# First row maxima in the projection stage, the choice of experts spread over attention

**Trace summary.** The page is one execution under the profiler, slowest core; times in us unless marked ns, Lnnn a source line. Parts: engine busy times, 40 slices in busy tenths (PEclk is TensorE's granted clock), DMA queues, the critical chain, the costliest instruction groups (busy, mean ns, idle before and its releaser), DMA issues. The chain is left out here.

```text
span 2351.4 us, 87002 instructions
## 1 busy us (share of the span) xinstructions
PE 2233.1 (95%) x34337; PEld 1245.8 (53%) x34349; DVE 2040.1 (87%) x5711; ACT 1728.0 (73%) x4127; POOL 975.1 (41%) x1126
## 2 busy tenths in 40 slices
PE   7999994999999999999999999999999998999887
PEld 6777772444444444444444444444444443887665
DVE  7999989899999999999999999999999995574666
ACT  6777772788888888888888888888888887554000
POOL 6999996121232322323223233232332323323666
PEclk9999996899999999999999999999999999999999
DMA  6988985555543343443444434344343432897998
GB/s 208 290 295 299 304 272 195 169 168 195 182 131 121 121 142 104 137 127 118 141 143 134 129 114 138 114 129 135 114 135 118 122 111 73 271 324 242 312 348 280
DMA packets 258536, 423.54 MB, mean 180 GB/s; under 512 B 34256, under 2 KB 168656, under 8 KB 258000
## 3 DMA queue, kind: packets, MB, share of 16 engines
q1 hardware_dynamic: 245840, 384.41, 51.2%
q0 software_dynamic: 12288, 33.57, 4.1%
HBM read 226.50 MB, written 189.79 MB: 177 GB/s over the span
## 5 line engine op out<-in xcount | busy, mean ns | idle before, releaser
L934 DVE CUSTOM_DVE_ANT_0 dump<-ps_rows,mask 128x384 bf16<-128x384 f32 (+7 forms) x2048 | 1462.9, 755 | 107.8 <-issue 94.4
L909 ACT ACTIVATE probs<-ps_cols 128x512 f32<-128x512 f32 (+3 forms) x3072 | 1313.1, 499 | 214.4 <-PE ps_cols L1047 202.1
L1047 PE MATMUL ps_cols<-q_st,k_st 99*32 99x512 bf16 (+3 forms) x12288 | 880.8, 328 | 5.7 <-DMA q_st<-max_T 2.8
L994 PE MATMUL ps_rows<-k_st,q_st 96*32 96x384 bf16 (+3 forms) x12288 | 823.2, 330 | 15.4 <-DVE row_max L934 7.6
L881 POOL TENSOR_SCALAR_AFFINE_SELECT probs<-probs 128x512 f32<-128x512 f32 x512 | 324.8, 634 | 1105.2 <-ACT probs L909 1105.2
L1023 PE MATMUL ps_ctx<-probs,v_st 128*32 128x512 f32 (+3 forms) x6144 | 630.3, 485 | 0.9 <-POOL probs L881 0.8
L1047 PEld LDWEIGHTS ps_cols<-q_st,k_st 99*32 99x32 bf16 x12288 | 316.6, 95 | 402.2 <-ACT probs L909 260.4
L994 PEld LDWEIGHTS ps_rows<-k_st,q_st 96*32 96x32 bf16 x12288 | 280.6, 95 | 376.5 <-DVE row_max L934 282.3
L1023 PEld LDWEIGHTS ps_ctx<-probs,v_st 128*32 128x32 f32 x6144 | 166.1, 110 | 57.7 <-POOL probs L881 2.4
L934 DVE DVE_READ_ACCUMULATOR2_ANT row_max<- 128x1 f32 x2048 | 171.3, 84 | 0.1
L1213 POOL DMA_INDIRECT gate<-g_dram,slot x128 | 127.0, 992 | 60.8 <-issue 32.9
(11 more groups left out here) (115 smaller groups left out, 2203.4 us busy)
## 6 DMA issues: line engine op xcount, KB each, us to landing
parts_dram<-parts SPq DMA_DIRECT2D x64, 768.0 KB, 4.2
q_st<-parts_dram SPq DMA_DIRECT2D x384, 128.0 KB
k_st<-parts_dram SPq DMA_DIRECT2D x384, 128.0 KB
ctx_dram<-ctx_raw SPq DMA_DIRECT2D x128, 256.0 KB, 3.7
xs_dram<-zeros SPq DMA_DIRECT2D x36, 512.0 KB, 4.8
xs_sb<-xs_dram SPq DMA_DIRECT2D x72, 256.0 KB, 5.2
g_dram<-g_sb SPq DMA_DIRECT2D x72, 256.0 KB, 4.4
v_dram<-v_sb SPq DMA_DIRECT2D x32, 544.0 KB, 5.0
```

What stands on the lines that cost most here:

```text
L909: nc.scalar.activation(probs[:, k % PB, h, 0:w], ps_cols[(GH * k + h) % CB][:, 0:w], ACT.Exp).then_inc(exp_done, 1)
L934: nc.vector.tensor_tensor_reduce(out=dump[:, done % 2, 0:n], in0=ps_rows[:, 512 * bank:512 * bank + n], in1=mask[:, S - n:S], scale=1.0, s ...
L994: mm = nc.tensor.matmul(ps_rows[a:a + VW, 512 * (bank + c):512 * (bank + c) + w], q_st[r][0:KS, i // IB, q0 + a:q0 + a + VW], k_st[r][0:KS ...
L1047: mm = nc.tensor.matmul(ps_cols[(GH * k + h) % CB][a:a + VW, 0:w], k_st[r][:, j // IB, k0 + a:k0 + a + VW], q_st[r][:, c, h * 512 + q0 - 5 ...
```

**Starting point.**

| | before |
|---|---|
| median of 3 runs | 2354.95 us (2353.41 to 2357.38) |
| profiled execution | 2353.14 us, span 2351.4 us |
| TensorE matmul busy | 2233.1 us (95%) |
| VectorE busy | 2040.1 us (87%) |
| ScalarE busy | 1728.0 us (73%) |
| GpSimd busy | 975.1 us (41%) |

**Reference program.**

```python
xn = _layernorm(x, axis=-1)
q, k = _apply_rope(split_heads(xn @ W_q)), _apply_rope(split_heads(xn @ W_k))
scores = einsum('bhqd,bhkd->bhqk', q, k)          # causal mask, then softmax(scores / sqrt(16))
s = (attn @ v) @ W_o
logits = einsum('bsd,ed->bse', xn, w_router)
indices = argmax(softmax(logits), axis=-1)        # one expert of 8 for each token
h = where(h >= 0, h, 0.5 * h) ** 2                # h = xn @ w_fc[expert]
g = silu(h @ w_proj[expert])
out = x + s * g
```

**Modification.** The 32 row items of group 0 move from the start of attention to the end of the projection stage, after VectorE's last rotation, with two pairs of PSUM banks in turn. The operations of the choice leave the projection stage; each is put behind a certain row item of attention in VectorE's program, two places or so in each of groups 0 to 8, and its matmuls go into TensorE's program and take one of the four banks of the row scores each. GpSimd waits for the end of the choice before the first scatter. The buffers that both stages use are allocated around both.

```diff
@@ project_phase, tensor
-        pe.wait_ge(route, 6)
-        pe.wait_ge(consts_ready, CONSTS)
-        for e in range(E):
-            mm = nc.tensor.matmul(ps_f[0][:, 2 * e:2 * e + 2], onehot[:, e, :], ones_b[:, 0:2], start=True, stop=True)
-        mm.then_inc(totals_ready, 1)
...
+        def first_row_item(n):
+            i, h = FIRST_ITEMS[n]
+            if n >= 2:
+                pe.wait_ge(rows_done, n - 1)
+            q0 = h * 512 + i * P % 512
+            width = (i + 1) * P
+            for c in range((width + 511) // 512):
+                w = min(512, width - 512 * c)
+                for a in range(0, P, VW):
+                    mm = nc.tensor.matmul(pairs[n % 2][a:a + VW, 512 * c:512 * c + w],
+                                          first_in[0][0:KS, i * P // 512, q0 + a:q0 + a + VW],
+                                          first_in[1][0:KS, c, h * 512:h * 512 + w], start=True, stop=True,
+                                          tile_position=(0, a))
+            mm.then_inc(first_scores, 1)
+
+        pe.wait_ge(first_in[3], LOAD)
+        pe.wait_ge(v_ready, NS)
+        for n in range(len(FIRST_ITEMS)):
+            first_row_item(n)
@@ project_phase, vector
-        choose()
...
+        def first_row_item(n):
+            i, h = FIRST_ITEMS[n]
+            width = (i + 1) * P
+            if n >= 2:
+                dve.wait_ge(rows_done, n - 1)
+            dve.wait_ge(first_scores, n + 1)
+            dve.nop(nofuse=True)
+            at = h * (512 // P) + i % (512 // P)
+            nc.vector.tensor_tensor_reduce(out=dump[:, n % 2, 0:width], in0=pairs[n % 2][:, 0:width],
+                                           in1=mask[:, S - width:S],
+                                           scale=1.0, scalar=LOWEST, op0=ALU.add, op1=ALU.max,
+                                           accum_out=row_max[:, i * P // 512, at:at + 1]).then_inc(rows_done, 1)
@@ attention_phase
+    TOTALS, COUNTS, RANKS = (3, 7), (4, 7), ((5, 7), (5, 23))
+    CHOICES = (TOTALS, COUNTS) + RANKS
+    CHOICE_READ = (7, 9, 15, 16)
+    CHOICE_DONE = 22
...
@@ attention_phase, gpsimd, scatter(n)
             if n == CLEAR_GROUPS:
                 pool.wait_ge(xs_cleared, 16 * CLEARS)
+                pool.wait_ge(route, CHOICE_DONE)
@@ attention_phase, vector
-        for t in range(NI):
-            row_item(0, t, *FIRST_ROWS["row", t][:2])
-            if HALF_ITEMS <= t < HALF_ITEMS + MAX_OPS:
-                split_max(0, 0, t - HALF_ITEMS)
+        def choose(n, t, bank):
+            if (n, t) == (0, 7):
+                nc.vector.tensor_reduce(best[:], logits[:], axis=mybir.AxisListType.X, op=ALU.max).then_inc(route, 1)
+                nc.vector.tensor_scalar_add(ids_low[:], ids_sb[:], -float(E)).then_inc(route, 1)
+            if (n, t) == (0, 23):
+                dve.wait_ge(route, 2)
+                nc.vector.tensor_tensor(is_best[:], logits[:], best[:].unsqueeze(2).broadcast_to((P, SUBS, E)),
+                                        ALU.is_equal).then_inc(route, 1)
...
+            if (n, t) == (8, 3):
+                dve.wait_ge(route, 20)
+                nc.vector.tensor_scalar(block_expert[:], expert[:], float(E - 1), None, ALU.min).then_inc(route, 1)
+                nc.vector.tensor_copy(token_row[:], best[:]).then_inc(route, 1)
+
+        for i in range(MAX_OPS):
+            split_max(0, 0, i)
@@ attention_phase, vector, group(n), after each row item t
+                    bank = PLACES[n]["choice", CHOICES.index((n, t))][1] if (n, t) in CHOICES else None
+                    choose(n, t, bank)
@@ attention_phase, tensor
+        def choice_matmul(which, slot, bank, before):
+            banks_free(before)
+            at = ps_rows[:, 512 * bank:512 * (bank + 1)]
...
-        for t in range(NI):
-            row_item(0, t, *FIRST_ROWS["row", t])
         transpose_max(0, 0, *FIRST_ROWS["max", 0])
         pe.wait_ge(ones_set, 2 * RING - 1)
```

More of the change, by code:

```diff
@@ L96, in first_operands, with first_maxima, choice, sb @@
     return q, k, v, loaded
+def first_maxima(nc, ctx):
+    row_max = ctx.enter_context(nc.sbuf_tensor("row_max", [P, S // 512, GH * 512 // P], F32))
+    dump = ctx.enter_context(nc.sbuf_tensor("dump", [P, 2, S], BF16))
+    rows_done = ctx.enter_context(nc.semaphore("rows_done"))
+    return row_max, dump, rows_done
+def choice(nc, ctx):
+    def sb(name, shape, dt=F32):
+        return ctx.enter_context(nc.sbuf_tensor(name, shape, dt))
+    return (sb("logits", [P, NS, E]), sb("ids_sb", [P, E]), sb("earlier", [P, P], BF16), sb("ones_b", [P, P], BF16),
+            sb("lower_e", [P, E, E]), sb("block_start", [P, B * S // BLK]), sb("block_id", [P, NBLK]))
 def load_operand(sp, i, parts_dram, v_dram, b, r, q, k, v, loaded):
@@ L109, in load_operand, with project_phase @@
         sp.dma_start(v[:, 0:NB * V_ROW].rearrange("p (c n) -> p c n", c=TPB), src).then_inc(loaded, 16)
-def project_phase(nc, ctx, x, w_all, rope, expert_ids, parts_dram, v_dram, xn_dram, tables, first_in, consts):
+def project_phase(nc, ctx, x, w_all, rope, expert_ids, parts_dram, v_dram, xn_dram, first_in, first_max, chosen_from,
+                  consts):
     def sb(name, shape, dt=F32):
@@ L121, in sem @@
         return ctx.enter_context(nc.semaphore(name))
-    slot, block_expert = tables
+    row_max, dump, rows_done = first_max
+    logits, ids_sb, earlier, ones_b, lower_e, block_start, block_id = chosen_from
     ident, ident_b, mask = consts
@@ L144, in project_phase @@
     parts = sb("parts", [P, 2, 2, PARTS, 2 * TOK], BF16)
[L146 to L170, removed]
+    pairs = [ctx.enter_context(nc.psum_tensor(f"ps_{n}", [P, 1024], F32)) for n in ("f", "vr")]
+    ps_f, ps_vr = [[pair[:, 512 * i:512 * (i + 1)] for i in range(2)] for pair in pairs]
     ps_qk = [bank(f"ps_qk{i}") for i in range(4)]
-    ps_vr = [bank(f"ps_vr{i}") for i in range(2)]
     x_loaded = [sem(f"x_loaded{u}") for u in range(XR)]
@@ L201, in project_phase @@
     xn_stored = [sem(f"xn_stored{u}") for u in range(2)]
[L202 to L205, removed]
+    first_scores = sem("first_scores")
+    FIRST_ITEMS = [(i, h) for i in range(NB) for h in range(GH)]
     def by_group(w, a):
@@ L501, in _ @@
             rotate(m)
-        choose()
-        ROUTED = 6
-        dve.wait_ge(totals_ready, 1)
         dve.wait_ge(consts_ready, CONSTS)
[L507 to L540, removed]
@@ L541, in _ @@
-        dve.wait_ge(route, ROUTED + 15)
-        nc.vector.tensor_copy(slot[:], best[:]).then_inc(route, 1)
+        for n in range(len(FIRST_ITEMS)):
+            first_row_item(n)
     @block.tensor
@@ L593, in _, with attention_phase @@
             heads(m, 1)
-        pe.wait_ge(route, 6)
-        pe.wait_ge(consts_ready, CONSTS)
-        for e in range(E):
-            mm = nc.tensor.matmul(ps_f[0][:, 2 * e:2 * e + 2], onehot[:, e, :], ones_b[:, 0:2], start=True, stop=True)
-        mm.then_inc(totals_ready, 1)
[L600 to L612, removed]
+        def first_row_item(n):
[14 more added lines that the diff above has]
+        pe.wait_ge(v_ready, NS)
+        for n in range(len(FIRST_ITEMS)):
+            first_row_item(n)
+def attention_phase(nc, ctx, parts_dram, v_dram, ctx_dram, xn_dram, xs_dram, tables, w_fc, w_proj, expert_in, first_in,
+                    first_max, chosen_from, consts):
     def sb(name, shape, dt=F32):
@@ L630, in attention_phase @@
     N = B * NG
+    SUBS = NT * SUB
     RING = NG
@@ L636, in attention_phase @@
     v_st = [first_in[2]] + [sb(f"v_st{r}", [P, V_COLS]) for r in range(1, RING)]
-    dump = sb("dump", [P, 2, S], BF16)
+    row_max, dump, rows_done = first_max
+    token_row, block_expert = tables
+    logits, ids_sb, earlier, ones_b, lower_e, block_start, block_id = chosen_from
     xs_sb, w_all, xs_loaded, weights_loaded = expert_in
     _, ident_b, mask = consts
-    row_max = sb("row_max", [P, HALVES, GH * IB])
     max_parts = sb("max_parts", [P, HALVES, PARTS, GH * IB], BF16)
@@ L648, in attention_phase @@
     zeros = sb("zeros", [P, 4 * D])
+    ids_low = sb("ids_low", [P, E])
+    best = sb("best", [P, SUBS])
+    is_best = sb("is_best", [P, SUBS, E])
+    first_best = sb("first_best", [P, SUBS])
+    onehot = sb("onehot", [P, E, SUBS], BF16)
+    sub_total = sb("sub_total", [P, E], BF16)
+    before_sub = sb("before_sub", [P, E, SUBS], BF16)
+    exceeds = sb("exceeds", [P, E, B * S // BLK])
+    n_blocks = sb("n_blocks", [P, E])
+    lower_n = sb("lower_n", [P, E, E])
+    first_block = sb("first_block", [P, E])
+    end_block = sb("end_block", [P, E])
+    first_row = sb("first_row", [P, E])
+    past = sb("past", [P, NBLK, E])
+    expert = sb("expert", [P, NBLK])
+    row_of = sb("row_of", [P, E, SUBS])
     RB = 4
@@ L658, in attention_phase @@
     slot_ready = sem("slot_ready")
-    rows_done = sem("rows_done")
+    route = sem("route")
+    totals_ready = sem("totals_ready")
+    counts_ready = sem("counts_ready")
+    ranks_ready = sem("ranks_ready")
     max_moved = sem("max_moved")
```

(138 more changed lines are left out.)

**Predicted.** VectorE, then loads, bound the transition; TensorE and VectorE run almost tied inside attention. A gain of 8 us against 8.5 us lost (7.5 VectorE, 1 matmuls) gave about no change: 2355 us, range 2347 to 2362.

**Effect.** About level: a run takes 0.31% more time than it did.

| | before | after |
|---|---|---|
| median | 2353.31 us (12 runs, 2348.28 to 2357.38) | 2360.62 us (11 runs, 2357.70 to 2363.87) |
| ratio | | 1.0031, 95% interval 1.0022 to 1.0040 |
| span of the profiled execution | 2351.4 us | 2356.4 us |
| first column scores of attention start | 419.55 us | 411.88 us |
| context copy of group 9, first half | 651.59 us | 658.67 us |

The account below looks back on a forecast made before the run.

Parts of the forecast that it names:

- The start of attention: At attention's start, maxima end near 391.5; loads and filling hold the columns until near 411.5, not 419.5: 8 us gained.
- The size of the choice: In groups 0 to 8 of attention, the choice's operations add up to about 16 us of VectorE, an estimate.
- The slack: Over nine attention groups, VectorE's slack is 1.6 us each, about 14 us, only partly usable; about 7.5 us lost.
- The strongest case on the other side: In attention, the gaps absorb most blocks, only 2 us is lost, time 2349 us; chance of faster 0.34.

**Why the change is slower, and which step of the prediction failed.**

**Main cause.** The choice of experts was 23.3 us of VectorE time between two stages, and taking it out let attention's first column scores start 7.7 us earlier. Spread over groups 0 to 8 of attention it is 16.7 us of VectorE time, and there VectorE had no time to give: with the choice left out altogether groups 0 to 8 ran 13.4 us shorter and the kernel took 2345.96 us, 0.9974 of the kernel before, where the change takes 1.0031 of it (2360.62 us against 2353.31 us). Another 1.4 us stayed with the choice left out; 1.0 us of it lies in the first half of group 0, where TensorE's clock stood at 0.50 for 6.7 us instead of 4.7 us. So -7.7 + 13.4 + 1.4 = +7.1 us at group 9; it is +7.6 us at the end of attention, and +7.3 us between the medians. (The profiled executions differ by only 5.0 us; the last stage took from 355 to 360 us in the profiled executions of this study.)

The split into 13.4 and 1.4 us is not two losses of which one could be taken back alone. With the maxima of group 0 back at the start of attention and the choice spread, the clock rose after 4.9 us, and yet the first half of group 0 took 11.92 us, against 11.95 us in the changed kernel, 11.79 us with no choice, 11.07 us with five operations moved ahead of it (clock up after 4.9 us) and 10.81 us before. In the changed kernel the first wide operation of the choice stands where TensorE is still at the lower clock, and it and the small one beside it cost 0.16 us; where the clock was up early, that half was 1.1 us longer than before. That VectorE has time to give there because TensorE is the slower one is a reading of these numbers, not a test of its own.

**The forecast time.** Forecast were 2355 us, range 2347 to 2362, with slower the least likely outcome at 0.24. The measured 2360.62 us lie in the range, near its upper end, and the change is slower, clear of the noise (1.0022 to 1.0040).

**The start of attention: right.** The prediction said that the maxima would end near 391.5, that the loads and the filling behind them would hold the columns until about 411.5 instead of 419.5, a gain of 8 us and not 23. Measured: 391.7, 411.88 and 7.67 us. (The 391.7 owe a little to luck: the maxima began at 365.1 instead of 366 and took 26.6 us instead of 25.) With the load of the maxima issued ahead of one group's operand loads the columns started at 406.68, held then by GpSimd's filling, and the kernel took 1.0020 of the kernel before: the two causes lie one behind the other. What the prediction did not see is that moving the maxima does nothing here: with the maxima back in their old place and only the choice spread, the columns started at 410.98 and the kernel took 2359.99 us, the same. Before, the loads that now stand bare had been issued while the maxima ran: 17.4 of the 27 us of the maxima. With the maxima back, their load waits for them; with the maxima moved, it waits for the operand loads; both end at 408.5 to 408.7.

**The size of the choice: right.** About 16 us of VectorE were forecast; 22 operations with 16.7 us in all were run, or 14.25 us of busy time where overlaps are counted once.

**The slack: the step that failed.** VectorE is busy 87.7 of 94 us in attention, and the prediction took the rest, 1.6 us a group, about 14 us over nine groups, for slack that a block of 1.2 us can use in part. So it let 8.5 of the 16 us be absorbed and charged 7.5 us for the choice on VectorE and 1 us for its matmuls. Measured is 13.4 us for both. VectorE's busy time in the same 94 us (541 to 635) was 87.50 us after the change, and over groups 0 to 8 its idle time was 17.3 us with the choice and 18.2 us without it: 0.9 us was absorbed. Those gaps are, as the timelines read, the handover itself, VectorE waiting for TensorE to fill a bank that VectorE had just freed. An operation set between two maxima delays the freeing, TensorE runs out of banks (0.82 us after an operation of 1.22 us), and the next gap on VectorE is there as before, since TensorE is late by as much. By operation, the delay that groups 0 to 8 took on (difference of the copies, after less before; the halves of groups in which no operation stands took on 0.25 us in all):

| operations | VectorE us | delay us |
|---|---|---|
| one wide and one small, first half of group 0 | 1.39 | 1.14, of which 0.98 also without the choice |
| six wide ones, groups 0 to 3 and 6, each | 1.22 | 0.95 to 1.04 |
| the last reduction, group 7 | 1.96 | 1.97 |
| two smaller ones, groups 6 and 7, each | 0.75 | 0.47 to 0.50 |
| one that reads the first matmuls of the choice, group 3 | 0.16 | 0.51 |
| two that read matmuls of the choice, groups 4 and 5, each | 0.69 | 0.56 and 0.70 |
| one more that reads such a matmul, group 5, late | 0.69 | 1.90 |
| five short ones at four places of group 4 | 1.91 | 0.59 |
| two short ones, group 8 | 0.41 | 0.13 |

About 0.2 us of a wide block is swallowed where it stands, of which 0.08 us is overlap with its neighbours; the short ones that read no matmul cost less than they last. That could not be turned into a gain: with the eight widest cut into quarters at 32 places, VectorE's idle time did fall by 2.2 us, but its busy time rose by 3.5 us, and attention got 1.3 us longer, not 3 us shorter (2361.34 us for the kernel). Two of the four operations that read a matmul of the choice cost more than VectorE's time. In the dearer one a choice matmul took a bank of a pair that the next 1,024-wide item needs whole, TensorE waited 1.05 us for that bank, and VectorE then waited 0.73 us for the next item. That reading is from the trace alone.

**The strongest case on the other side** (the gaps absorb most blocks, 2 us lost, faster) fell by the same number. The operations of the choice are free where VectorE's time is: with five wide operations put in the 13 us in which VectorE waits for the first load, the kernel took 2356.56 us, about 4.7 us below the change by the ratios (1.0011 against 1.0031), and attention's groups 0 to 8 were 4.8 us shorter, 3.9 us of it by the operations moved. That is still not faster than the kernel before (interval 1.0001 to 1.0020). Both measures together, the load of the maxima ahead and five operations in the wait, were not run.

**What to carry to other kernels.**

Idle time of an engine that passes buffers back and forth with another need not be slack: look at who stands when it is late, and whether the other engine is busy nearly all the time too. Cutting an operation into pieces costs time of its own on its engine, here more than the gaps gave. A chain taken out of a transition is worth only what the next thing behind it (loads, fillings, the order of issue) leaves, and work that seems exposed there may have been hiding those. Work that must be somewhere goes first into waits for a transfer, here 13 us of VectorE at the start of a stage.

**What the runs showed of the hardware that was not expected.**

How much GpSimd slowed VectorE went by the kind of operation on both sides. In the kernel before, two VectorE operations on two SBUF tensors of 1,024 columns took 3.10 and 3.03 us while GpSimd ran its subtractions; the same two took 1.23 us each during GpSimd's memset of k_st. A tensor_scalar on 16 columns took 3.50 us during that memset, which is four fills of 3.49 us each in that run, and 0.17 us without it. The first of the two, in the kernel before, and then both kinds in the kernel with five operations in the wait:

```profile
368.77 3.10 DVE L483 TENSOR_TENSOR is_best<-logits,best 128x1024 f32<-128x1024 f32 x1
```

```profile
393.35 3.50 DVE L943 TENSOR_SCALAR max_parts<-row_max 128x16 bf16<-128x16 f32 x1 [0.33 <-PEq L1510]
...
405.10 1.23 DVE L966 TENSOR_TENSOR is_best<-is_best,ids_low 128x1024 f32<-128x1024 f32 x1
```

The six operations moved into the wait had been expected to take some 11 us, as if the memset slowed them like the subtractions, and they took 8.4 us. The Trainium skill, page SBUF — State Buffer, section "SBUF: two separate sides", has the rule: GpSimd and VectorE take a shared pair of ports in turn for a whole instruction, and a VectorE operation with two SBUF inputs contends only with a GpSimd operation that reads SBUF. The rows of the two operations on two tensors agree with it: a memset reads nothing.

TensorE's clock at the start of attention did not rise at the same point in each kernel. It went from 0.50 (1.2 GHz) to 1.00 (2.4 GHz) 4.7 us after the first column scores in the kernel before and 4.9 us after them with the maxima back in their old place, where TensorE had made row scores until about 4 us earlier, and 6.7 us after them with the choice left out, after 20 us nearly idle. With five operations in the wait it rose after 4.9 us with 12 us idle and a transpose ahead, as in the changed kernel (6.6 us). So what the engine did before is not all of it, and what is stays open.
